# First images loaded ahead of the weights, and the second layer's weights prepared inside the second stage, in a two-layer vision tower on one core

## The chip, the core and the metric

The kernel runs on one core of one Trainium2 chip. The core has five engines with a queue of instructions each: TensorE (PE, matmuls and transposes into the eight PSUM banks), VectorE (DVE), ScalarE (ACT), GpSimd (POOL) and SyncE (SP, which here only issues DMA transfers). Engines wait for one another through semaphores, and each takes its instructions in program order. The metric is the device time of one execution in microseconds (us), lower is better.

## The reference

64 images of 3 x 224 x 224 become 196 tokens of 64 channels each, and two layers of attention and feed-forward follow. Everything is float32.

```
h = patches(x) @ L0_tok_W.T + L0_tok_b                # 16x16 patches, 196 tokens per image
h = h + attn0(layernorm(h))                           # 8 heads of width 64, one K and V, softmax over 196 tokens, Wo
h = h + moe(layernorm(h), Wg, W1, W2)                 # 8 experts, hidden 256, the best 2 by a softmax gate
h = h + attn1(layernorm(h), Wx, Wq, Wk, Wv, Wo, W1, W2)  # linear attention of rank 4, and a gelu MLP of 256
out = h + ffn1(layernorm(h), wr, w1, w2)              # the 97 best tokens of each image by a router
```

## The kernel before, in words

Images go in pairs: 32 pairs j, each 392 tokens. There are two stages with all 32 pairs in each; the tokens h of all pairs stay in SBUF between them.

**Stage one** (`body1` on every engine) does the patch projection and attn0. `run_lagged` runs iterations i, and `at(lag, step)` does a step for pair i - lag; pairs are in flight over five lags. The order of steps is written by hand in each engine's `body1`. Per pair: SP loads the six image planes (`load_x`, two images m of three colours each) into `x_sb`; POOL copies them in four `spread_x` steps into `x_px`, a view of the buffer `hid`; PE projects them (`tok_part`, 16 matmuls of w_tok against hid); ACT stores the tokens; DVE and POOL do norm a; PE makes scores, ACT exponentials, PE transposes and weighs with v; the context goes to DRAM and back through SP (`write_ctx`, `read_ctx`) because its layout changes; `out_proj` (four pieces k), `add_attention` on DVE, `h1_turn` on PE and `store_h1` on ACT add it to h. For the last pair 31 this runs in iterations 35 (`out_proj` piece 0) and 36 (pieces 1 to 3).

**Stage two** (`body2`) does the experts, the second layer and the output, again with five lags. Its first steps for a pair: DVE takes the statistics of norm m (`norm_stats`), POOL makes the scale and applies it, PE transposes (`turn_xm`), ACT and DVE split the result into a high and a low part (`hi_xm`, `lo_xm`), and PE runs the gate (`gate_mm`) and the 16 first expert matmuls (`ff1`), each followed by a relu on ACT; `turn_gate` and `spread_gate` bring the gate's weights to the experts, and `ff2` follows. PE begins stage two when all 32 pairs have been stored (`wo_added`).

**Set-up.** Ahead of both stands the preparation of the weights. 54 loads, shared between SP's and ACT's queue in turn, fill raw copies: 13 of the first layer (`w_first`), then 41 of the rest (`w_loaded`), most of them very small. Raw W1 (L0_ffn_W1) lies in `hid`, where the images are to be spread, raw W2 in `prob_t[1]`. PE transposes the first layer's weights, DVE copies or splits them out of PSUM (`start` and `finish` keep the two in step, bank by bank); then, once `w_loaded` is complete, DVE fills block-diagonal matrices (`bdq`, `bdk`, `bdv`, 20 small copies) and PE and DVE form the products of layer two (`wx`, `bfull`, `wqk`, `qb`, `kb`, `vt`, `u0` to `u3`, `b1m`). Only then does PE enter stage one. SP issues the first images behind its weight loads, and POOL waits with the first spread for the copies of W1 out of `hid`:

```
sp.wait_ge(S["zeroed"], 2)                                # after all of SP's weight loads
pool.wait_ge(S["setup_done"], idx["w1_3"] + 1)            # before POOL's body1
pe.wait_ge(S["setup_done"], len(SETUP) + 1)               # before PE's body1
pe.wait_ge(S["wo_added"], NP)                             # before PE's body2
```

Of the kernel before, what the change touches and what calls it, by code (L numbers as in the profile page):

```python
# [18 lines left out]
F32 = mybir.dt.float32  # L19
F32R = mybir.dt.float32r  # L20
ALU = mybir.AluOpType
# [3 lines left out]
C = 64  # L25
# [23 lines left out]
WO_AFTER = 3  # L49
KEPT = 5  # L50
# [40 lines left out]
def run_lagged(eng, pairs, depth, body):  # L91

    for i in range(pairs + depth):
        body(i, lambda lag, i=i: 0 <= i - lag < pairs)


def vit_tower(nc, a, out):
    B = a["x"].shape[0]
    NP = B // 2
    with ExitStack() as ctx:  # L100
# [92 lines left out]
        w1_n = hid[:, :, :, :].rearrange("p a b t -> p (a b t)")[:, 0:HCH * 2 * C].rearrange("p (q c) -> p q c", q=HCH)  # L193
        w2_n = prob_t[1][:, 0:EP * 256].rearrange("p (q n) -> p q n", q=EP)
# [51 lines left out]
        sems("w_first w_loaded consts_ready zeroed setup_mm setup_done setup_link")  # L246

        for n in NORMS:
# [24 lines left out]
                 "wx", "bfull", "wqk", "qb", "kb", "vt", "u0", "u1", "u2", "u3", "b1m"]  # L273
# [34 lines left out]
        N_FIRST = 13  # L308

        def weight_loads():  # L310
            col = lambda v: v.rearrange("(p a) -> p a", a=1)
            L = []
            L.append((wtok_n, a["L0_tok_W"]))
            for k in range(2):
                w = slice(k * C, (k + 1) * C)
                L.append((wq_n[:, :, w], a["L0_attn_Wq"].rearrange("(n o) c -> o n c", n=HEADS)))
                L.append((wv_n[:, w], a["L0_attn_Wv"]))
                L.append((wg_n[:, w], a["L0_ffn_Wg"]))
                L.append((w1_n[:, :, w], a["L0_ffn_W1"].rearrange("e (k p) c -> p (e k) c", k=2)))
                L.append((wk_dup[:, k * C:(k + 1) * C], a["L0_attn_Wk"]))  # L320
            L.append((wo_n, a["L0_attn_Wo"]))
            L.append((w2_n, a["L0_ffn_W2"].rearrange("(q r) d n -> (r d) q n", r=2)))
            assert len(L) == N_FIRST
            for k in range(2):
                L.append((tok_b[k * C:(k + 1) * C, :], col(a["L0_tok_b"])))
# [29 lines left out]
        N_LOADS = len(weight_loads())  # L355
# [1438 lines left out]
```

## Time and profile before

| | |
|---|---|
| median of 3 runs | 1891.78 us (1889.9 to 1894.56) |
| profiled execution, own time | 1893.48 us |
| its span, first to last instruction | 1891.7 us |
| PE busy | 1790.1 us (95% of the span) |
| DVE, ACT, POOL busy | 1433.2, 1322.1, 975.9 us |

The page divides the span into 40 slices of 47.3 us; stage one fills the first twenty, stage two the rest. The windows give each engine's busy time in a stretch, the timeline the instructions in order of time, and the chain the work that ended last, followed back from the end.

### The profile page before, as it was taken

What the parts mean: (1) busy time and instruction counts of PE and PEld (TensorE: products, weight loads), DVE (VectorE), ACT (ScalarE), POOL (GpSimd) and SP (SyncE); (2) the same over time, 40 slices, a digit from 0 to 9 for tenths busy, and PEclk for the clock granted to TensorE, in tenths of its full rate; (3) what the DMA queues carried; (4) which work ended last, traced back from release to release, by engine and by line L of the source; (5) the groups of instructions that cost most, each with busy time, mean ns of one, the idle gap of its engine ahead of it and who ended that gap; (6) DMA issues with size and microseconds to landing.
All of it is one profiled execution on the core that took longest, in us unless ns stands there. A gap on an engine that the chain in (4) does not pass through costs nothing.

```text
span 1891.7 us, 43012 instructions
## 1 busy us (share of the span) xinstructions
PE 1790.1 (95%) x14156; PEld 1275.7 (67%) x14156; DVE 1433.2 (76%) x4903; ACT 1322.1 (70%) x3834; POOL 975.9 (52%) x978
## 2 busy tenths in 40 slices
PE   3799999999999999999969999999999999999976
PEld 3467667666766666676646677767776777677755
DVE  5476777677677767767736888888888888888863
ACT  0476777777677777767736788887888788878852
POOL 3544554554455445445024666666656665666542
PEclk7799999999999999999989999999999999999975
DMA  8256545655654565564200000000000000000000
GB/s 112 49 108 120 112 101 111 125 99 107 122 111 102 110 125 101 105 122 95 67 25 2 3 4 6 6 6 4 6 6 6 4 5 6 6 4 6 5 5 7
DMA packets 138779, 105.19 MB, mean 56 GB/s; under 512 B 45184, under 2 KB 125888, under 8 KB 138560
## 3 DMA queue, kind: packets, MB, share of 16 engines
q1 hardware_dynamic: 131376, 101.32, 27.5%
q10 hardware_dynamic: 7184, 1.14, 0.6%
q8 instruction: 115, 1.88, 0.5%
q14 instruction: 104, 0.85, 0.1%
HBM read 70.31 MB, written 32.11 MB: 54 GB/s over the span
## 4 chain that ended last, share of the span: by engine, by line
PE 84%; DVE 9%; ACT 2%; issue 2%; ACTq 1%; DMA 1%; POOL 1%; DVEq 0%; POOLq 0%; SPq 0%
PE bank L594 66%; PE bank L756 10%; PE bank L778 3%; DVE prob_t L1423 3%; PE bank L708 2%; DVE x_parts L1303 1%; DVE n L1423 1%; ACTq L1087 1%; DVE prob L1548 1%; ACT prob L1200 1%; PE bank L875 1%; DMA br_b<-in_L_ffn_br_dram 1%; PE bank L997 0%; PE bank L931 0%; ACT prob L1105 0%
## 5 line engine op out<-in xcount | busy, mean ns | idle before, releaser
L1105 ACT ACTIVATE prob<-bank,nmax 98x196 f32<-98x196 f32 x1024 | 421.4, 435 | 62.3 <-DVE nmax L1438 60.8
L497 POOL COPY hid<-x_sb 64x1568 f32<-64x1568 f32 x128 | 392.7, 3068 | 115.1 <-DVE y_a L1423 80.8
L1189 ACT ACTIVATE hid<-bank,b_c 128x392 f32<-128x392 f32 x512 | 279.3, 584 | 107.2 <-PE bank L594 106.8
L1438 DVE TENSOR_REDUCE nmax<-bank 98x2 f32<-98x392 f32 x512 | 264.6, 558 | 99.3 <-PE bank L594 99.2
L756 PEld LDWEIGHTS bank<-ident,prob 98*98 98x98 f32 x2048 | 178.9, 128 | 70.3 <-issue 35.8
L756 PE MATMUL bank<-ident,prob 98*98 98x98 f32 x2048 | 222.4, 252 | 0.9 <-DVE prob_t L1449 0.6
L1105 ACT ACTIVATION_READ_ACCUMULATOR prob<-bank,nmax 98x1 f32 x1024 | 222.7, 217 | 0.0
L594 PE MATMUL bank<-x_a,g_sb 64*98 64x196 f32 x2048 | 216.7, 340 | 6.1 <-ACT prob L1105 2.6
L594 PEld LDWEIGHTS bank<-x_a,g_sb 64*98 64x98 f32 x2048 | 159.6, 163 | 69.4 <-issue 54.7
L594 PE MATMUL bank<-x_parts,w_hi 128*128 128x392 f32 x512 | 198.4, 387 | 0.4 <-ACT hid L1189 0.3
L594 PE MATMUL bank<-hid,w_t 128*64 128x392 f32 x1024 | 198.1, 508 | 0.6 <-ACT hid L1189 0.6
L594 PE MATMUL bank<-prob_t,v_tok 98*64 98x392 f32 x1024 | 192.4, 496 | 0.7 <-DVE ctx_sb L1303 0.7
L1116 ACT ACTIVATE prob_t<-bank 98x392 f32<-98x392 f32 x256 | 128.9, 504 | 90.2 <-PE bank L756 90.2
L453 POOL TENSOR_TENSOR ve_a<-mv_a,eps 98x4 f32<-98x4 f32 x32 | 6.4, 199 | 351.0 <-DVE mv_a L1411 351.0
L594 PE MATMUL bank<-x_parts,w_lo 128*128 128x392 f32 x512 | 175.0, 342 | 0.0
L1472 DVE COPY ctx_t<-bank 128x392 f32<-128x392 f32 x128 | 72.1, 563 | 135.0 <-PE bank L594 135.0
L520 POOL TENSOR_TENSOR prob<-prob 128x392 f32<-128x392 f32 x96 | 106.4, 1108 | 129.6 <-DVE prob L1548 122.0
L1449 DVE COPY prob_t<-bank 98x392 f32<-98x392 f32 x256 | 142.6, 557 | 6.3 <-PE bank L756 6.3
L455 POOL TENSOR_TENSOR rstd<-ve,half 98x4 f32<-98x4 f32 x128 | 133.3, 1041 | 10.0
L594 PEld LDWEIGHTS bank<-x_parts,w_hi 128*128 128x128 f32 x512 | 96.9, 189 | 52.0 <-issue 45.8
L1423 DVE TENSOR_SCALAR prob_t<-ctx_sb,mv,rstd 98x128 f32<-98x128 f32 x256 | 112.2, 496 | 1.0 <-POOL rstd L455 1.0
L594 PEld LDWEIGHTS bank<-prob_t,v_tok 98*64 98x64 f32 x1024 | 70.2, 136 | 57.7 <-issue 49.3
(237 smaller groups left out, 3737.2 us busy)
## 6 DMA issues: line engine op xcount, KB each, us to landing
x_sb<-in_x_dram SPq DMA_DIRECT2D x192, 196.0 KB, 5.8
ctx_scratch<-ctx_sb SPq DMA_DIRECT2D x128, 196.0 KB
ctx_r<-ctx_scratch SPq DMA_DIRECT2D x64, 392.0 KB, 4.2
v_scratch<-v_lin SPq DMA_DIRECT2D x32, 98.0 KB, 2.1
v_tok<-v_scratch SPq DMA_DIRECT2D x64, 49.0 KB
out_dram<-ctx_sb SPq DMA_DIRECT2D x64, 49.0 KB
hid<-in_L_ffn_W_dram SPq DMA_DIRECT2D x1, 512.0 KB
hid<-in_L_ffn_W_dram ACTq DMA_DIRECT2D x1, 512.0 KB
```

The source lines that it names most:

```text
L455: nc.gpsimd.tensor_tensor(rstd[n][:, :], ve[n][:, :], half[:, :], ALU.pow).then_inc(S[f"pow_{n}"], 1)
L497: nc.gpsimd.tensor_copy(dst, src[:, :, :, HALF_PX * half:HALF_PX * (half + 1)])\
L520: nc.gpsimd.tensor_tensor(prod[:, 0, :], prod[:, 0, :], prod[:, ep, :], ALU.add).then_inc(S["prod_sum"], 1)
L594: return nc.tensor.matmul(o, l, r, start=start, stop=stop)
L756: last = nc.tensor.transpose(bank[PT_BANK[t % 2]][0:CH, q * CH:(q + 1) * CH], p[:, 4 * hh + q, tc * CH:(tc + 1) * CH], ident[0:CH, 0:CH])
L1105: last = nc.scalar.activation(prob[c][0:CH, n * TOK:(n + 1) * TOK], bank[b][0:CH, i * TOK:(i + 1) * TOK], ACT.Exp, bias=nmax[c][:, n:n + 1 ...
L1116: nc.scalar.activation(prob_t[c][0:CH, q * 4 * CH:(q + 1) * 4 * CH], bank[6][0:CH, 0:4 * CH], ACT.Copy).then_inc(S["pt_act"], 1)
L1189: nc.scalar.activation(hid[:, ep % 2, q % 4, :], bank[q % 2][:, 0:PAIR], ACT.Relu, bias=b1_c[:, q:q + 1]).then_inc(S["relu_done"], 1)
L1423: last = V.tensor_scalar(o, x, mv[n][:, g, 0:1], rstd[n][:, g:g + 1], ALU.subtract, ALU.mult)
L1438: V.tensor_reduce(nmax[c][:, n:n + 3:2], bank[slot_banks("q", j, s // 2)[k % 2]][0:CH, 0:PAIR].rearrange("p (n t) -> p n t", n=2), AX_X, A ...
L1449: V.tensor_copy(prob_t[c][0:CH, q * 4 * CH:(q + 1) * 4 * CH], bank[1][0:CH, 0:4 * CH]).then_inc(S["pt_dve"], 1)
L1472: V.tensor_copy(ctx_t[:, :], bank[7][:, 0:4 * CH]).then_inc(S["pv_kept"], 1)
```

## The change

**Loads.** The loads are in three groups with a semaphore each: `w_first` (token weights and bias, Wq, Wk, Wv, Wo: 10 loads), `w_ffn` (W1 in three parts, Wg, W2 in two parts: 10), `w_loaded` (the other 39). SP first issues the three planes of image 0, ACT those of image 1, then each its half of the three groups. Raw W1 and W2 go into `ctx_r`, which stage one writes only later; `hid` and `prob_t[1]` hold no raw weights any more. POOL waits only for the images and for the zeroing, which moves from `x_sb` to `hid` itself; its copies are 48 partitions high instead of 64.

**Set-up.** PE enters stage one after the first layer's weights (`w2_1`). Layer two's set-up moves: DVE's 20 small copies and the splits of m1, f1 and wr to the end of stage one (`setup_bd`), the products into iteration 1 of stage two (`setup_wx`, `setup_qkv`, `setup_u`).

**Hand-over.** Iteration 0 of stage two (norm m of pair 0) stands ahead of iteration 35 of stage one, and iteration 36 (the rest of pair 31) inside iteration 1 of stage two. The condition "all pairs stored" moves behind iteration 1. Since bank 0 is then still used by stage one, `ff1` uses banks 1 and 7, and the last feed-forward bank 0.

```diff
+        spare = [ctx_r[k // 2][k % 2][:, :, :].rearrange("p k t -> p (k t)") for k in range(4)]
+        w1_in = [spare[k][:, 0:n * 128].rearrange("p (q c) -> p q c", q=n) for k, n in enumerate((6, 6, 4))]
...
+        def load_x(eng, j, m):
+
+            for ch in range(3):
+                p = IMG_ROW * m + PATCH * ch
+                src = a["x"].rearrange("(j m) c (r q) w -> j m c q r w", m=2, q=PATCH)[j, m, ch]
+                eng.dma_start(x_sb[p:p + PATCH, :, :], src).then_inc(x_ld[m], 16)
+
+        def load_weights(eng, k):
+
+            for n, loads in (("w_first", first_loads()), ("w_ffn", expert_loads()), ("w_loaded", late_loads())):
+                for dst, src in loads[k::2]:
+                    eng.dma_start(dst, src).then_inc(S[n], 16)
...
         @block.sync
         def _(sp):
+            load_x(sp, 0, 0)
...
+                load_weights(sp, 0)
...
+                        if j == 0 and k == 0:
+                            pool.wait_ge(S["pv_ready"], 4 * NP - 1)
...
-                src = x_sb[IMG_ROW * m:IMG_ROW * (m + 1), :, :].rearrange("p r (c q) -> p r c q", q=PATCH)
+                src = x_sb[IMG_ROW * m:IMG_ROW * m + 48, :, :].rearrange("p r (c q) -> p r c q", q=PATCH)
...
-            pool.wait_ge(S["setup_done"], idx["w1_3"] + 1)
+            pool.wait_ge(S["zeroed"], 2)
...
+            pe.wait_ge(S["w_ffn"], 16 * N_FFN)
             begin("wg")
...
-            pe.wait_ge(S["setup_done"], len(SETUP) + 1)
+            pe.wait_ge(S["setup_done"], idx["w2_1"] + 1)
...
-            run_lagged(pe, NP, DEPTH1, body1)
+            run_lagged(pe, NP, DEPTH1, body1, 0, NP + DEPTH1 - 2)
...
                 at(1, ff1, 0)
+                if i == 1:
+                    setup_wx()
...
                 at(1, turn_gate)
+                if i == 1:
+                    setup_qkv()
                 at(3, l1_mt)
                 at(1, ff1, 3)
+                if i == 1:
+                    setup_u()
+                    body1(NP + DEPTH1 - 1, lambda lag: lag == DEPTH1)
                 at(1, spread_gate, 0)
+                if i == 1:
+                    first_of("u")
...
+            pe.wait_ge(S["exp_done"], 16 * NP)
+            run_lagged(pe, NP, DEPTH, body2, 0, 1)
+            run_lagged(pe, NP, DEPTH1, body1, NP + DEPTH1 - 2, NP + DEPTH1 - 1)
+            pe.wait_ge(S["pt_dve"], 8 * NP)
+            pe.wait_ge(S["pt_act"], 8 * NP)
+            pe.wait_ge(S["ctx_norm"], 4 * NP)
+            run_lagged(pe, NP, DEPTH, body2, 1, 2)
             pe.wait_ge(S["wo_added"], NP)
-            run_lagged(pe, NP, DEPTH, body2)
+            run_lagged(pe, NP, DEPTH, body2, 2, NP + DEPTH)
...
+            load_x(act, 0, 1)
...
-            act.wait_ge(S["w_loaded"], 16 * (N_LOADS - N_FIRST))
+                load_weights(act, 1)
+            act.wait_ge(S["w_first"], 16 * N_FIRST)
...
-            run_lagged(dve, NP, DEPTH1, body1)
-
+            run_lagged(dve, NP, DEPTH1, body1, 0, NP + DEPTH1 - 2)
+            setup_bd()
...
-            run_lagged(dve, NP, DEPTH, body2)
+            run_lagged(dve, NP, DEPTH, body2, 0, 1)
+            run_lagged(dve, NP, DEPTH1, body1, NP + DEPTH1 - 2, NP + DEPTH1 - 1)
+            run_lagged(dve, NP, DEPTH, body2, 1, NP + DEPTH)
```

On PE, between the last attention transposes of pair 31 (ctx_t) and the first gate matmul (wg_hi), there stood in before (ctx_r with wo_t is the output projection, h_t its turn, ident with prob_t the transposes of norm m):

```order
L778 MATMUL bank<-ident,ctx_t 98x128 x4
L594 MATMUL bank<-ctx_r,wo_t 64x196 x8
L800 MATMUL bank<-ident,h_t 98x128 x2
L594 MATMUL bank<-ctx_r,wo_t 64x196 x8
L800 MATMUL bank<-ident,h_t 98x128 x2
L708 MATMUL bank<-ident,prob_t 128x98 x4
L594 MATMUL bank<-wg_hi,x_parts 98x8
```

The transposes of norm m stood behind the projections of both last pairs. At the same place of PE there stands now:

```order
L767 MATMUL bank<-ident,ctx_t 98x128 x4
L621 MATMUL bank<-ctx_r,wo_t 64x196 x2
L697 MATMUL bank<-ident,prob_t 128x98 x4
L621 MATMUL bank<-ctx_r,wo_t 64x196 x6
L789 MATMUL bank<-ident,h_t 98x128 x2
L621 MATMUL bank<-ctx_r,wo_t 64x196 x2
L621 MATMUL bank<-wg_hi,x_parts 98x8
```

They now stand ahead of three quarters of pair 30's projection and of all of pair 31's, three quarters of which have gone into the next iteration. On DVE, between pair 31's last normalise (ctx_sb) and the low part of norm m (x_parts), there stood in before:

```order
L1303 TENSOR_TENSOR ctx_sb<-bank,rsum 98x512
L1303 TENSOR_TENSOR h_t<-bank,h_t 128x196 x2
L1407 BN_STATS st_m<-h 98x6 x4
L1411 BN_AGGR mv_m<-st_m 98x2 x4
L1303 TENSOR_TENSOR x_parts<-bank,x_parts 64x392
```

The two additions of the attention (h_t) led, and the statistics of norm m followed. At the same place of DVE there stand now, behind 18 more of the small copies:

```order
L1420 COPY bdk<-k_n 32x4
L1421 COPY bdv<-v_n 32x32
L1378 TENSOR_SCALAR m_hi<-m_n,g_dup 128x256
L1379 SCALAR_TENSOR_TENSOR m_lo<-m_n,g_dup,m_hi 128x256
L1378 TENSOR_SCALAR f_hi<-f_n 128x256
L1379 SCALAR_TENSOR_TENSOR f_lo<-f_n,f_hi 128x256
L1424 CAST wr_hi<-wr_n 128x98
L1355 TENSOR_TENSOR wr_lo<-wr_n,wr_hi 128x98
L1465 BN_STATS st_m<-h 98x6 x4
L1469 BN_AGGR mv_m<-st_m 98x2 x4
L1355 TENSOR_TENSOR h_t<-bank,h_t 128x196
L1355 TENSOR_TENSOR x_parts<-bank,x_parts 64x392
```

The 26 steps of layer two stand ahead of norm m, and one addition has gone behind it. On PE in iteration 1 of stage two, around the gate's turn (comb), there stood in before (x_parts with w_hi and w_lo are `ff1`):

```order
L594 MATMUL bank<-x_parts,w_lo 128x392
L594 MATMUL bank<-x_parts,w_hi 128x392
L594 MATMUL bank<-x_parts,w_lo 128x392
L875 MATMUL bank<-ident,comb 64x98 x4
L594 MATMUL bank<-x_parts,w_hi 128x392
```

One `ff1` followed the other. At the same place of PE there stands now:

```order
L621 MATMUL bank<-x_parts,w_lo 128x392
L909 MATMUL bank<-ident,comb 64x98 x4
L621 MATMUL bank<-bdq,wx_dup 128x32 x2
L621 MATMUL bank<-bdk,wx_dup 128x32 x2
L621 MATMUL bank<-bdq,wxa 98x32 x2
L621 MATMUL bank<-wxa,bdk 32x1 x2
L621 MATMUL bank<-wxa,bdv 128x65 x2
L621 MATMUL bank<-x_parts,w_hi 128x392
```

Five groups of layer two's products have come between the gate's turn and the next `ff1`; two more `ff1` matmuls later follow wo_n with vt, pair 31's projection and its turn.

## Rows read from the trace of the kernel before

**Rows 1.** The page's slices: granted TensorE clock in tenths of full speed.

```profile
PEclk7799999999999999999989999999999999999975
```

**Rows 2.** Windows: stretch, length, busy us of PE, PEld, DVE, ACT, POOL, clock, DMA share, GB/s.

```profile
500.00:600.00 100.00, 99.75 (x892) 69.40 (x888) 69.58 (x174) 70.86 (x286) 47.55 (x21) 1.00 0.59 117
...
2.00:13.30 11.30, 0.01 (x1) 0.01 (x1) 6.53 (x11) 0.00 (x0) 2.80 (x8) 1.00 1.19 217
33.00:38.00 5.00, 0.00 (x0) 0.00 (x0) 4.97 (x6) 0.00 (x0) 4.87 (x2) 0.50 0.91 120
```

**Rows 3.** Chain that ended last, first 100 us: start us, us, what.

```profile
21.00 10.62 DMA br_b<-in_L_ffn_br_dram
32.68 2.87 DVE bdq L1366
40.30 3.91 PE bank L594 x20
44.68 2.00 PE bank L594 x17
```

**Rows 4.** Timeline of the start: start us, us, engine, line, operation, out<-in, idle before.

```profile
13.29 1.90 PE L605 MATMUL bank<-ident,prob 64*48 64x64 f32 x16 [13.29 <-DMA prob_t<-in_L_ffn_W_dram]
19.18 0.27 PE L621 MATMUL bank<-ident,wg_n 8*128 8x8 f32 x1
25.83 1.28 DVE L1358 COPY w_t<-bank 128x512 f32<-128x512 f32 x2
26.55 12.04 POOL L497 COPY hid<-x_sb 64x1568 f32<-64x1568 f32 x4 [21.23 <-DVE w_t L1358]
48.80 4.38 PE L594 MATMUL bank<-hid,w_tok 128*64 128x196 f32 x32 [2.14 <-DVE wr_lo L1303]
...
125.81 2.87 PE L594 MATMUL bank<-hid,w_tok 128*64 128x196 f32 x32
```

**Rows 5.** Timeline of the hand-over from stage one to stage two.

```profile
949.61 0.69 DVE L1303 TENSOR_TENSOR ctx_sb<-bank,rsum 98x512 f32<-98x512 f32 x1 [0.79 <-PE bank L778]
955.92 2.41 PE L594 MATMUL bank<-ctx_r,wo_t 128*64 128x196 f32 x16 [4.04 <-DMA ctx_r<-ctx_scratch]
958.64 0.59 DVE L1407 BATCH_NORM_STATS2 st_m<-h 98x6 f32<-98x64 f32 x4
959.49 0.38 ACT L1136 ACTIVATE h<-bank 98x256 f32<-98x256 f32 x1 [7.18 <-PE bank L800]
959.73 0.20 POOL L453 TENSOR_TENSOR ve_m<-mv_m,eps 98x4 f32<-98x4 f32 x1 [54.31 <-DVE mv_m L1411]
963.12 0.89 PE L708 MATMUL bank<-ident,prob_t 98*128 98x98 f32 x4 [3.67 <-POOL prob_t L477]
965.20 0.33 PE L594 MATMUL bank<-wg_hi,x_parts 128*98 128x8 f32 x1 [1.19 <-DVE x_parts L1303]
```

**Rows 6.** Timeline of layer two's set-up at the start.

```profile
31.66 0.47 PE L639 MATMUL bank<-ident,wx_n 64*128 64x64 f32 x2 [6.91 <-DMA br_b<-in_L_ffn_br_dram]
31.93 0.95 PE L594 MATMUL bank<-ln1b,wx_n 64*128 64x1 f32 x4
38.77 0.17 DVE L1366 COPY bdq<-q_n 32x4 f32<-32x4 f32 x1
...
39.07 0.17 DVE L1368 COPY bdv<-v_n 32x32 f32<-32x32 f32 x1
45.38 1.12 DVE L1387 TENSOR_SCALAR u_w<-bank,g_aug 65x128 f32<-65x128 f32 x4 [0.85 <-PE bank L594]
46.78 0.34 DVE L1326 TENSOR_SCALAR m_hi<-m_n,g_dup 128x256 fp32r<-128x256 f32 x1
48.46 0.26 DVE L1303 TENSOR_TENSOR wr_lo<-wr_n,wr_hi 128x98 fp32r<-128x98 f32 x1
```

**Rows 7.** Windows of the first iteration of stage two, columns as in Rows 2.

```profile
964.00:970.00 6.00, 4.76 (x18) 3.56 (x17) 3.60 (x18) 2.43 (x6) 0.75 (x2) 0.50 0.00 0
970.00:976.00 6.00, 6.00 (x30) 3.30 (x32) 1.25 (x5) 4.33 (x9) 2.35 (x4) 0.99 0.01 3
```

More of the change, by code:

```diff
@@ L88, in end, with run_lagged @@
         assert self.k == self.n, (self.k, self.n)
-def run_lagged(eng, pairs, depth, body):
-    for i in range(pairs + depth):
+def run_lagged(eng, pairs, depth, body, first=0, end=None):
+    for i in range(first, pairs + depth if end is None else end):
         body(i, lambda lag, i=i: 0 <= i - lag < pairs)
@@ L996, in l3_wi @@
                 for g in range(G):
-                    last = nc.tensor.transpose(bank[7][0:CH, 400 + g:401 + g], w_b[0:1, g_cols(g)], ident[0:1, 0:1])
+                    last = nc.tensor.transpose(bank[0][0:CH, 400 + g:401 + g], w_b[0:1, g_cols(g)], ident[0:1, 0:1])
                 last.then_inc(S["l3_wi"], 1)
@@ L1014, in turn_l3 @@
                 at_least(pe, S["l3_t"], j)
[L1015 removed]
+                turn_norm(flat(x4), bank[0], "ln_6", j, "l3_xt")
             def l1_qm(j):
@@ new lines, in setup_wx @@
+            def setup_wx():
+                start("wx")
+                wx_t = bank[5][:, 0:2 * C].rearrange("p (k c) -> p k c", k=2)
+                zero.mark(V.tensor_copy(wx_dup[:, :, 0:C], wx_t))
+                zero.mark(V.tensor_copy(wx_dup[:, :, C:2 * C], wx_t))
+                finish(V.tensor_copy(wxa[:, :, 0:C], wx_t))
+                start("bfull")
+                zero.mark(tt(m1_bias[:, :], bank[6][:, 2:4], mb1_c[:, :], ALU.add))
+                finish(tt(wxa[:, :, C], bank[6][:, 0:2], bx_c[:, :], ALU.add))
@@ new lines, in setup_qkv @@
+            def setup_qkv():
+                start("wqk")
+                finish(split(wqk_hi[:, :], wqk_lo[:, :], bank[5][:, 0:64], g1_dup[:, 0:1]))
+                start("qb")
+                finish(V.tensor_copy(q_bias[:, :], bank[6][0:CH, 0:32]))
+                start("kb")
+                finish(V.tensor_copy(k_bias[:, :], bank[2][0:32, 0:1]))
+                start("vt")
+                finish(V.tensor_copy(vt[:, :, :], bank[3][:, 0:2 * (C + 1)].rearrange("p (k c) -> p k c", k=2)))
@@ L1400, in ln_stats, with setup_u @@
+            def setup_u():
+                start("u")
+                for i in range(4):
+                    last = V.tensor_scalar(u_w[:, i::4, :],
+                                           bank[(5, 6, 2, 3)[i]][0:C + 1, 0:2 * C].rearrange("p (k o) -> p k o", k=2),
+                                           g1_aug[:, 0:1], None, ALU.mult)
+                    if i < 3:
+                        zero.mark(last)
+                finish(last)
             def ln_stats(n, j, src, ready, ready_at):
@@ L1666, in store_w_i @@
             def store_w_i(j):
-                store(j, w_i[:, :], bank[7][0:CH, 400:404], "l3_wi", "l3_wis")
+                store(j, w_i[:, :], bank[0][0:CH, 400:404], "l3_wi", "l3_wis")
             def add_fx(j):
```

234 lines of the change are left out of this document (110 added, 124 removed).

## The prediction

> **What bounds the kernel now.** I read the page's slices first, then the windows by stage, then the chain that ended last and the timeline at the two places the change touches. The slices show a granted TensorE clock near full from the third slice on, with three weak spots: the start, the hand-over in the middle, the end [rows 1]. The windows show why only these count: in the body of stage one PE is busy 99.75 of 100 us at full clock [rows 2], so whatever moves the first matmul of stage one moves everything behind it by as much, and nothing on POOL, ACT or the DMA queues inside stage one is worth anything.
>
> The chain at the start runs through the weight loads up to the landing of br_b, the very last weight, then through small DVE copies and the matmuls that prepare layer two; only at 48.80 does the first token matmul run, released by wr_lo, the last DVE step of that preparation [rows 3, 4]. What the first token matmul needs in substance is older: the four POOL copies that spread the images end at 26.55 + 12.04 = 38.6, the expert weights are finished on DVE at 25.83 + 1.28 = 27.1 [rows 4]. The reader is to see two delays on top of each other: layer two's set-up (38.6 to 48.8), and the spread itself, which begins late because the images are loaded last and its target holds W1.
>
> **The start, step by step.** The sum is made against the profiled execution (1893.48 us). Six image loads of 196 KB, 1.204 MB, now go ahead of the weights, three on SP and three on ACT. *What they cost the weights*: one image moved alone in a stretch of 5 us at a mean 120 GB/s with a DMA share of 0.91, where the weights at full load showed 1.19 and 217 GB/s [rows 2]. So an image takes 0.91/1.19 x 5 = 3.8 to 5.0 us; I take 4.0, the two 8.0. The bounds are 5.5 (both written side by side at 217 GB/s) and 10.0 (120 GB/s over the whole stretch). I stay near one after another since the same 16 engines serve both queues, and no row shows images faster. Loading begins at about 2 us, so the images land near 10.
>
> POOL then spreads: 10 + 12.04 = 22. The narrower copies (48 partitions for 64) have the same 1568 elements each; I take no change, and a quarter less would not matter since POOL is not what comes last. The zeroing memset has the same shape as before and lies ahead of that landing.
>
> The weights up to W2 landed at 13.29; 8.0 later is 21.3 [rows 4]. The first group (token, Wq, Wk, Wv, Wo) lands earlier, and its PE and DVE work (13.29 to 19.18, 5.9 us) fits into the wait for the experts. From the first expert transpose (19.18) to the end of the last DVE copy (27.1) took 7.9; so the experts are ready at 21.3 + 7.9 = 29.2, seven after the spread, and the first token matmul runs at 29.3. **Gain 48.8 - 29.3 = 19.5** (bounds 17.5 and 22.0). What is late next is the expert preparation, not the images; were the images' cover gone, each us of it would cost one.
>
> *Clock*: the token matmuls took 4.38 us there and 2.87 in the body of stage one [rows 4]; the expert transposes on PE now end only a DVE copy or two before them, so most may run at the upper level: between 0 and 1.5, I take 1.0 more.
>
> The queues moved past: SP sends 30 weight loads after three images before it can send the next pair's images; those need room only freed by the spread at 16 to 22, so nothing waits. ACT sends its loads first and then waits for w_first instead of the last weight, which is earlier. The bank swap (0 and 1 to 1 and 7; 7 to 0) changes no instruction; taken at nothing.
>
> A rule speaks against the first move. The Trainium skill, page "SBUF — State Buffer", section "Door 1: The DMA port swizzle", says that a transfer to 16 partitions reaches four of sixteen ports (104 GB/s there), and the section on two DMAs to both halves that they serialise. By it the images would take 11.6 us and the gain would be 15.9. The trace's 120 GB/s is above that figure, so the sum goes by the row.
>
> **The hand-over, step by step, on the clock of before.** DVE ends the last normalise at 949.61 + 0.69 = 950.3 [rows 5]. Now 20 small copies follow: five start 0.075 apart [rows 6], so 1.6 us; then the splits, 46.78 to 48.72, 1.94 [rows 6]; 953.85. From the statistics of norm m to its transposes took 963.12 - 958.64 = 4.48 [rows 5]: 958.3. Behind that wait on PE's queue stand the rest of pair 30's projection and its turn, and behind those everything of stage two; in before PE did pair 30's part at once. The transposes take 0.89 (959.2), three quarters of a 2.41 us projection 1.8 (961.0), add, turn and store from that projection's end (955.92 + 2.41 = 958.33) to 959.49 + 0.38, which is 1.54 (962.55), and hi and lo part 965.20 - 963.12 - 0.89 = 1.19: the gate matmul at 963.75 instead of 965.20, **1.45 gained**. POOL's new wait for the last weighings is met long before; POOL itself had been idle for 54.31 us there [rows 5].
>
> Then PE meets the set-up inside pair 0's iteration. At half clock it takes 0.47 + 0.95 for wx [rows 6], 3.91 for q, k and v, 2.00 for u and b1m [rows 3]. The clock in before was 0.50 from 964 to 970 and 0.99 after [rows 7]; so I put wx and b1m (2.4) at half, the other 4.9 at full (2.5). Pair 31's projection at full: 0.9. The u copies on DVE (1.12 [rows 6]) and the add and turn behind them (1.16) are exposed but for that projection: 1.4. Sum 7.2, less about 1.1 of waits for relu that PE had there anyway (busy 4.76 of 6 us [rows 7]): 6.1. **Net cost 6.1 - 1.45 = 4.6.** Bounds: nothing left over (-1.5, all hidden behind ACT's relus) and everything at half clock (8).
>
> **Sum**: 1893.5 - 19.5 - 1.0 + 4.6 = 1877.6. The median of the runs is 1.7 below the profiled execution: 1876.
>
> **Rivals.**
> *Less gain, 0.17.* The images hold the weights up for 10.0 us (gain 17.5), no clock is gained, and the set-up runs at half clock (8): 1893.5 - 17.5 + 8 = 1884, on the median 1882. For it: the hand-over's clock row of 0.50, and that DVE's set-up now stands ahead of norm m. Against: PE has more work there than before, so the clock should rise no later. By the figure of the Trainium skill's SBUF page alone (15.9 for 19.5) the time would be 1879.5, inside this case.
> *More gain, 0.18.* The two images move side by side (22.0 gained, 1.5 of clock) and the set-up costs the hand-over nothing: 1893.5 - 23.5 = 1870, on the median 1868; with part of it 1865 to 1871. For it: the loads come from two queues to different partitions. Against: the same engines carry both.
> *The images come no earlier in effect, 0.03.* If the first token matmul still waited for a late load, or the spread got slower on 48 partitions, the time would stay at 1886 to 1897. Against: no wait in the changed order names a late load before the hand-over.
> *Slower, 0.02.* While POOL copied, one of layer two's small DVE copies took 2.87 us instead of 0.17 [rows 3, 6]. The 20 copies now stand at the end of stage one, ahead of norm m. If POOL were copying there, each blocked one would cost 2.9 on the path; from 6 blocked copies (15.9 / 2.9) the gain is gone, with ten the kernel stands at 1876 + 29 = 1905. Against: POOL's 54.31 idle us there.
>
> **How the numbers follow.** Forecast (1871 to 1880): 0.60; less gain 0.17, more 0.18, no effect 0.03, slower 0.02. The range leaves out the ends of the two middle rivals: 1868 to 1883. About 0.3%, 5.7 us, is what a measurement of this kernel can tell from no change: faster 0.95, same 0.03, slower 0.02.
>
> **What would show it.** First token matmul near 29, released by the last w_t copy on DVE; images' spread from 10 to 22; experts' transposes from about 21. At the hand-over: DVE's copies 0.08 apart directly behind the last normalise, PE idle some 8 us before norm m's transposes, then the gate matmul 14 us after that normalise began; about 5 us more than before until the first spread of the gate. A token matmul released by a POOL copy, copies of 2.9 us at the hand-over, or image loads landing after 13 would make the prediction wrong.

## The result, and the profile after

The changed kernel took 1883.2 us (median of 4 runs, 1880.19 to 1884.79) beside 1891.86 us for the kernel before on the same chip: a ratio of 0.995, 95% interval 0.9937 to 0.9962. It is 8.7 us faster where 15.9 were forecast (1876): above the forecast's 1871 to 1880, at the upper edge of the range of 1868 to 1883, and beside the 1882 of the "less gain" rival. The profiled execution took 1884.7 us with a span of 1882.9, against 1893.48 and 1891.7.

The start went much as worked out. Timeline of the changed kernel, the rows that answer to [rows 4]; columns: start us, length us, engine, line, operation, out<-in, idle time before it and what ended it:

```profile
10.37 12.07 POOL L524 COPY hid<-x_sb 48x1568 f32<-48x1568 f32 x4 [5.06 <-DMA x_sb<-in_x_dram]
...
22.24 0.27 PE L649 MATMUL bank<-ident,wg_n 8*128 8x8 f32 x1 [1.27 <-DMA ctx_r<-in_L_ffn_W_dram]
...
28.89 1.28 DVE L1410 COPY w_t<-bank 128x512 f32<-128x512 f32 x2
...
30.22 4.56 PE L621 MATMUL bank<-hid,w_tok 128*64 128x196 f32 x32 [2.46 <-DVE w_t L1410]
```

The images land at 10.37, the spread ends at 22.44, and the first token matmul runs at 30.22 instead of 48.80, released by the last copy of the expert weights: 18.58 us earlier. Stage one carries that through: its last normalise stands at 931.41 instead of 949.61 [rows 5], 18.2 earlier.

The hand-over gave half of it back. Its timeline, the rows that answer to [rows 5] and [rows 3, 6]:

```profile
931.41 0.69 DVE L1355 TENSOR_TENSOR ctx_sb<-bank,rsum 98x512 f32<-98x512 f32 x1 [0.79 <-PE bank L767]
932.02 0.15 DVE L1419 COPY bdq<-q_n 32x4 f32<-32x4 f32 x1
...
935.96 0.60 DVE L1465 BATCH_NORM_STATS2 st_m<-h 98x6 f32<-98x64 f32 x4
...
940.44 0.89 PE L697 MATMUL bank<-ident,prob_t 98*128 98x98 f32 x4 [8.64 <-POOL prob_t L504]
...
946.16 0.30 PE L621 MATMUL bank<-wg_hi,x_parts 128*98 128x8 f32 x1
...
954.90 0.95 PE L621 MATMUL bank<-bdq,wx_dup 128*128 128x32 f32 x4
...
960.73 2.23 PE L621 MATMUL bank<-ctx_r,wo_t 128*64 128x196 f32 x12
...
963.77 0.44 PE L621 MATMUL bank<-comb_t,pick_r 64*128 64x392 f32 x1
```

From the last normalise to the gate matmul it is 14.75 us (before: 949.61 to 965.20, 15.59). From the gate matmul to the first spread of the gate (the last row) it is 17.61 us; before it was 7.25 (965.20 to 972.45). The whole hand-over is thus 32.36 us instead of 22.84, 9.5 longer, and 18.2 - 9.5 = 8.7 is what is left.

Windows of the changed kernel, the rows that answer to [rows 2, 7]; columns: stretch, length, busy us of PE, PEld, DVE, ACT, POOL, granted clock, DMA share, GB/s:

```profile
500.00:600.00 100.00, 99.68 (x880) 68.09 (x876) 72.47 (x183) 72.18 (x292) 54.18 (x24) 1.00 0.57 107
...
936.00:940.00 4.00, 0.00 (x0) 0.00 (x0) 0.94 (x8) 0.00 (x0) 2.71 (x5) 0.50 0.29 90
940.00:946.00 6.00, 4.54 (x22) 2.42 (x22) 0.91 (x2) 0.77 (x2) 0.29 (x1) 0.50 0.01 3
...
946.00:961.00 15.00, 14.91 (x78) 12.87 (x78) 5.88 (x32) 5.30 (x10) 3.08 (x5) 0.50 0.00 0
...
962.00:963.00 1.00, 0.95 (x6) 0.24 (x2) 0.02 (x1) 0.00 (x0) 0.00 (x0) 0.58 0.00 0
963.00:964.00 1.00, 0.58 (x3) 0.35 (x3) 0.36 (x1) 0.12 (x1) 0.00 (x0) 1.00 0.00 0
```

PE is idle from 932 to 940.4, busy with short pauses up to 946, and then nearly without a pause (14.91 of 15 us); from 936 on the granted clock reads 0.50. It is back within the microsecond from 962 to 963, some 16 us behind the gate matmul. Before, it was back some 5 us behind it [rows 7].

### The profile page after: what moved, and what is told of

Its sections match the earlier page's. It is cut to its first block, busy times and chain, and to the rows that moved or that the text cites. A ratio compares the mean times of both kernels' runs of the same rounds, so it can differ in the third digit from the quotient of the medians.

```text
span 1882.9 us, 43018 instructions
## 1 busy us (share of the span) xinstructions
PE 1792.4 (95%) x14156; PEld 1275.9 (68%) x14156; DVE 1427.0 (76%) x4903; ACT 1321.6 (70%) x3834; POOL 974.9 (52%) x978
## 4 chain that ended last, share of the span: by engine, by line
PE 86%; DVE 9%; ACT 2%; issue 2%; SPq 1%; POOL 1%; DMA 0%; POOLq 0%; DVEq 0%; ACTq 0%
PE bank L621 67%; PE bank L745 11%; PE bank L767 3%; DVE prob_t L1481 3%; PE bank L697 2%; DVE n L1481 1%; DVE x_parts L1355 1%; DVE prob L1606 1%; ACT prob L1250 1%; SPq L383 1%; PE bank L909 1%; PE bank L1031 0%; PE bank L965 0%; DMA ctx_r<-in_L_ffn_W_dram 0%; PE bank L789 0%
## 5 line engine op out<-in xcount | busy, mean ns | idle before, releaser
L524 POOL COPY hid<-x_sb 48x1568 f32<-48x1568 f32 x128 | 392.5, 3067 | 99.0 <-DVE y_a L1481 80.9
```

The source lines that it names most:

```text
L524: nc.gpsimd.tensor_copy(dst, src[:, :, :, HALF_PX * half:HALF_PX * (half + 1)])\
```

## The experiments

Theory A: the start has two delays on top of each other (late images, layer two's set-up), and the hand-over cost more than forecast because PE idles 8.64 us there and then does the set-up at half clock, with other work queued behind it. Rivals: the hand-over is a chain of hand-shakes whose length has nothing to do with the clock (B), or the narrow set-up matmuls hold the clock down themselves (C). The table has the hand-over of every profiled execution (us; times from the timelines, differences worked out), and the time of the runs against the kernel before on the same chip. The table ends at the first spread of the gate for a reason: from there to the end the code is in substance the same everywhere, but the profiled executions took 915.2 us (e_x2) to 922.5 (e_warm), the others 917.4 to 919.3, with 72 and 95 us of it at half clock in those two (worked out from windows of 10 us). A few microseconds of a span can thus come from stage two alone:

| kernel | first token matmul | last normalise | normalise to gate | gate to spread | ratio to before, interval |
|---|---|---|---|---|---|
| before | 48.80 | 949.61 | 15.59 | 7.25 | 1 |
| changed | 30.22 | 931.41 | 14.75 | 17.61 | 0.995, 0.9937 to 0.9962 |
| e_img_last | 43.09 | 944.89 | 14.77 | 17.49 | 1.0018, 1.0009 to 1.0028 |
| e_img_only | 43.33 | 943.96 | 10.81 | 9.65 | 0.996, 0.9946 to 0.9973 |
| e_bd_late | 29.57 | 929.32 | 10.96 | 17.37 | 0.993, 0.9915 to 0.9945 |
| e_warm | 30.13 | 930.64 | 14.71 | 14.28 | 0.994, 0.9925 to 0.9955 |
| e_warm2 | 29.88 | 930.92 | 13.10 | 13.12 | 0.9941, 0.9916 to 0.9967 |
| e_seq | 30.18 | 929.90 | 15.39 | 7.27 | 0.9901, 0.9884 to 0.9917 |
| e_setup_gap | 28.94 | 930.17 | 9.99 | 8.01 | 0.9878, 0.9863 to 0.9893 |
| e_tok_early | 22.75 | 927.63 | 14.76 | 13.79 | 0.9937, 0.9918 to 0.9957 |
| e_both | 22.82 | 924.80 | 14.95 | 6.15 | 0.9866, 0.9847 to 0.9886 |
| e_x2 | 22.77 | 924.41 | 15.12 | 6.14 | 0.9842, 0.9829 to 0.9856 |

### One part alone: the images last again (e_img_last)

```diff
-            load_x(sp, 0, 0)
             with nc.allow_non_contiguous_dma(reason="bias vectors, a few kB in all"):
                 load_weights(sp, 0)
+            load_x(sp, 0, 0)
```

The same on ACT's queue for image 1.

> The changed kernel with the first pair's images loaded behind all weights again, everything else as changed. Theory A (at the start two independent delays were taken away, the set-up and the late images): the images land near 26 as in the kernel before, the spread ends near 38.6, the first token matmul runs there on PE instead of 30.2, and the time is 8 us above the changed kernel's, 1891, about that of the kernel before; the expert weights land about 9 us earlier than 22.2 without any effect. Rival B (most of the gain is the set-up that left the start, and the images' place matters little since the copies on POOL could start as soon as both are in): the time rises by 3 at most, to 1886.

1897.24 us, a little slower than the kernel before (1893.59 there; 0.2%, the interval clear of 1). Its start:

```profile
30.93 12.01 POOL L524 COPY hid<-x_sb 48x1568 f32<-48x1568 f32 x4 [25.61 <-DMA x_sb<-in_x_dram]
...
43.09 5.10 PE L621 MATMUL bank<-hid,w_tok 128*64 128x196 f32 x32 [24.89 <-POOL hid L524]
```

The mechanism is A's, the size is not: the images landed at 30.9, not 26, so the first token matmul ran at 43.1, not 38.6. (SP gets to them only at 21.57, behind all its weight loads.) B's 3 us at most is out. The run says more than it was meant to: with the set-up moved and the images left where they were, the start gains 48.80 - 43.09 = 5.71 us, the hand-over loses 9.4, and the kernel is slower than before.

### The other part alone: the set-up back at the start (e_img_only)

```diff
             pe.wait_ge(S["setup_done"], idx["w2_1"] + 1)
...
+            setup_wx()
+            setup_qkv()
+            setup_u()
+            first_of("u")
```

This stands ahead of PE's `body1`, and on DVE likewise, `setup_bd` first. The calls in `body2` and behind stage one go.

> The changed kernel with layer two's set-up back at the start, ahead of the first token matmul, as in the kernel before; images first and the begin of stage two as changed. It prices the set-up's move. Theory A (the move gains at the start what lies between the late weights' landing and the set-up's end, and pays it back in the hand-over): the last weights land at 31.0 as in the run with the set-up in the first iteration; the DVE copies (3.9), the wx copies (1.3), q, k and v on PE (4.1) and u (0.7 and 1.1) follow without POOL's spread in their way, so the first token matmul runs at 42 to 43 instead of 30.2; the hand-over from last normalise to first spread of the gate is about 22 instead of 32.4 us; time within 3 us of the changed kernel's, so the move of the set-up is worth next to nothing as it was made. Rival B (the set-up takes as long at the start as in the kernel before, whose first token matmul ran at 48.8): first token matmul near 48, time 5 to 7 above the changed kernel, about 1889 to 1891.

1885.54 us, 0.996 of before: not to be told from the changed kernel's 0.995. Its start and hand-over:

```profile
32.00 0.16 DVE L1416 COPY bdq<-q_n 32x4 f32<-32x4 f32 x1 [2.04 <-DMA br_b<-in_L_ffn_br_dram]
...
41.34 0.74 PE L621 MATMUL bank<-wo_n,vt 32*65 32x64 f32 x16 [0.48 <-DVE vt L1443]
...
43.33 4.42 PE L621 MATMUL bank<-hid,w_tok 128*64 128x196 f32 x32 [1.25 <-DVE u_w L1448]
...
954.77 0.29 PE L621 MATMUL bank<-wg_hi,x_parts 128*98 128x8 f32 x1
...
964.42 0.44 PE L621 MATMUL bank<-comb_t,pick_r 64*128 64x392 f32 x1
```

```profile
954.00:960.00 6.00, 5.88 (x22) 4.06 (x20) 3.99 (x20) 2.42 (x6) 1.21 (x2) 0.50 0.00 0
960.00:961.00 1.00, 1.00 (x5) 0.72 (x4) 0.23 (x2) 0.55 (x2) 0.84 (x3) 0.50 0.00 0
961.00:962.00 1.00, 1.00 (x8) 0.84 (x7) 0.00 (x0) 0.93 (x3) 1.00 (x2) 0.86 0.00 0
962.00:970.00 8.00, 7.53 (x42) 3.88 (x43) 1.61 (x3) 4.03 (x9) 0.21 (x2) 1.00 0.01 2
```

As A said, within about 1.5 us. Without the set-up in it, the hand-over with stage two begun early is 20.46 us, 2.4 shorter than before; with the set-up in it 32.36. So the set-up as it was moved gains 43.33 - 30.22 = 13.1 us at the start and costs 32.36 - 20.46 = 11.9 in the hand-over. And the clock, here too at 0.50 behind PE's idle gap, is back some 6.5 us behind the gate matmul, not 16.

### DVE's share of the set-up behind norm m (e_bd_late)

```diff
             run_lagged(dve, NP, DEPTH1, body1, 0, NP + DEPTH1 - 2)
-            setup_bd()
...
             run_lagged(dve, NP, DEPTH, body2, 0, 1)
+            setup_bd()
```

> The changed kernel with DVE's 20 small copies and six splits of layer two's weights moved behind norm m's statistics of pair 0 (from 932.0 to 936.0 they stood ahead of them). Theory A: norm m is all that PE waits for there, so its statistics begin at 932.1, its transposes at 936.6 and the gate matmul at 942.3, all 3.9 us earlier; the copies run while POOL works on norm m; the time falls by 3 to 4, to 1879 to 1880. Rival B (the small copies now meet POOL's work on norm m and wait for it, 2.87 us each where one was blocked in the kernel before): the copies last 15 us or more and the time rises to 1890.

1879.67 us. Norm m's statistics follow the last normalise at once, and the gate matmul comes 10.96 us behind it instead of 14.75: 3.8 earlier, A's 3.9. The copies met POOL's work on norm m, and B's blocking was small:

```profile
929.92 0.60 DVE L1465 BATCH_NORM_STATS2 st_m<-h 98x6 f32<-98x64 f32 x4
...
932.47 0.59 DVE L1419 COPY bdq<-q_n 32x4 f32<-32x4 f32 x1
...
940.28 0.30 PE L621 MATMUL bank<-wg_hi,x_parts 128*98 128x8 f32 x1
...
957.65 0.44 PE L621 MATMUL bank<-comb_t,pick_r 64*128 64x392 f32 x1
```

One of 20 took 0.59 instead of 0.15, none 2.87. The ratio's interval overlaps the changed kernel's, so the time alone does not show the gain; the timeline does. PE's idle gap shrank from 8.64 to 4.78, and still the stretch behind the gate took 17.37 us: a shorter gap alone doesn't bring the clock back.

### Keeping PE busy in the gap (e_warm, e_warm2)

```diff
             pe.wait_ge(S["exp_done"], 16 * NP)
+            for n in range(16):
+                mm(bank[2][:, :], w1_hi[:, 0, :], w1_hi[:, 0:4, :].rearrange("p q n -> p (q n)"))
             run_lagged(pe, NP, DEPTH, body2, 0, 1)
```

The product is read by nobody; in e_warm2 there are 34.

> The changed kernel plus 16 matmuls on PE that nobody reads (128 x 512, bank 2, about 0.45 us each), put ahead of norm m's first transposes, where PE idled 8.64 us. Theory A (the hand-over lost 9.5 us instead of 4.6 because PE idled and its granted clock stayed at 0.50 from 936 to 960): the clock in 940 to 960 reads near 1.00, the first projection of pair 30 behind the transposes takes about 1.2 us instead of 2.23, layer two's set-up on PE about 3.7 instead of 7.3, and the first spread of the gate comes 4 to 6 us earlier (959 instead of 963.8); time 1877 to 1879. Rival B (the hand-over is a chain of hand-shakes between PE, DVE and ACT, whose length does not depend on PE's clock): the clock may read higher, but the spread of the gate stays within 1 us of 963.8 and the time at 1882 to 1884.

> The changed kernel with 34 instead of 16 idle matmuls on PE in the gap ahead of norm m (the 16 took 3.92 us, 0.245 each, and left 4.71 us idle; the clock read 0.69 and then 0.50, and rose near 954 instead of 960). 34 fill the gap to about 939.3. Theory A (PE's idle gap is what keeps the granted clock down behind it): the clock reads 0.9 to 1.00 from 936 to 960, the projection behind norm m's transposes takes 1.2 instead of 2.23 us, from gate matmul to first spread of the gate 11 to 13 us instead of 17.6 (14.3 with 16), and the kernel stands 5 to 7 us below the changed one. Rival C (the clock falls with layer two's narrow matmuls themselves, whatever stood ahead of them): the clock is up until the gate matmul and falls again at the set-up; from gate matmul to spread of the gate stays at 14 us or more, gain 2 to 4.

e_warm took 1880.67 us (before 1893.59 there). Its 16 matmuls were over after 3.92 us, so the gap was filled by half only, and the clock fell all the same: A's clock near 1.00 from 940 on did not come, it read 0.50 from 938 up to about 954.6. That is some 9 us behind the gate matmul instead of 16, and the spread came 4.1 us earlier than in the changed kernel (959.63), so B's "within 1 us" is out too. e_warm2 filled that gap. Windows of e_warm2:

```profile
931.00:944.00 13.00, 10.92 (x60) 7.86 (x57) 6.12 (x37) 0.77 (x2) 3.01 (x5) 1.00 0.17 48
...
941.00:944.00 3.00, 1.55 (x14) 0.61 (x11) 0.93 (x2) 0.77 (x2) 0.00 (x0) 1.00 0.00 0
944.00:945.00 1.00, 0.98 (x9) 1.00 (x10) 0.12 (x1) 0.00 (x0) 0.00 (x0) 0.92 0.00 0
945.00:946.00 1.00, 1.00 (x4) 0.72 (x3) 0.90 (x5) 0.38 (x1) 0.00 (x0) 0.50 0.00 0
946.00:951.00 5.00, 4.97 (x18) 4.12 (x18) 3.48 (x21) 2.15 (x6) 1.32 (x3) 0.50 0.00 0
951.00:952.00 1.00, 1.00 (x8) 0.81 (x8) 0.07 (x1) 0.93 (x2) 0.92 (x2) 0.67 0.00 0
952.00:958.00 6.00, 5.54 (x60) 4.16 (x60) 2.47 (x10) 2.37 (x6) 0.83 (x2) 1.00 0.01 3
```

The clock stayed at 1.00 through norm m and the projection (1.22 us instead of 2.23), which brought the gate matmul 1.65 us nearer: so far A. Then it fell between 944 and 945, during the gate's eight narrow matmuls and before any of the set-up, and came back between 951 and 952. That is neither A's clock of 0.9 and more throughout nor C's fall at the set-up. But the filler closed only the first gap: behind norm m's transposes PE waited again, for pair 30's add and store and for the split, and was busy for only 1.55 of the 3 us before the gate. So this run does not test a PE that was busy throughout. Nor does a pause alone say when the clock falls: in e_seq PE was busy for 0.32 of the 2 us from 970 to 972, and the clock read 1.00 there and behind it. Nor can the 13.12 us behind the gate be booked on the filler: e_tok_early, below, has none and shows 13.79. The runs of e_warm2 lay between 1874.03 and 1887.81, too far apart to tell it from the changed kernel.

### The same set-up in PE's idle gap (e_seq)

```diff
             pe.wait_ge(S["exp_done"], 16 * NP)
+            pe.wait_ge(S["pt_dve"], 8 * NP)
+            pe.wait_ge(S["pt_act"], 8 * NP)
+            body1(NP + DEPTH1 - 2, lambda lag: lag == DEPTH1)
+            setup_wx()
             run_lagged(pe, NP, DEPTH, body2, 0, 1)
+            setup_qkv()
+            body1(NP + DEPTH1 - 2, lambda lag: lag == DEPTH1 - 1)
+            for k in (1, 2, 3):
+                out_proj(NP - 1, k)
+            setup_u()
+            h1_turn(NP - 1)
```

The two `body1` calls are the rest of pair 30's projection and the first piece of pair 31's. DVE's order there is norm m's statistics, the add of pair 30, `setup_bd`, `setup_wx`, `lo_xm(0)`, `setup_qkv`, the add of pair 31, `setup_u`; ACT stores pair 31 behind `hi_xm(0)`.

> The changed kernel with the same set-up of layer two, but put into PE's idle time between the last projection and norm m instead of inside pair 0's iteration; norm m's statistics go ahead of DVE's small copies, and the rest of pair 30's and all of pair 31's projection ahead of the gate matmul. Theory A (the set-up is dear only where other work waits behind it; PE idles 8.64 us there): the gate matmul at about 947 (946.16 before), the first spread of the gate 7.3 us behind it at 954 instead of 963.8, time 1873 to 1876. Rival B (the set-up's own chain, PE to DVE to PE three times, is the cost wherever it stands): the gate matmul moves to 953 or later, time 1880 to 1884.

1873.65 us, 0.9901 of before, clearly below the changed kernel.

```profile
930.51 0.60 DVE L1465 BATCH_NORM_STATS2 st_m<-h 98x6 f32<-98x64 f32 x4
...
934.97 0.56 PE L697 MATMUL bank<-ident,prob_t 98*128 98x98 f32 x4 [1.62 <-POOL prob_t L504]
...
937.67 1.03 PE L621 MATMUL bank<-bdq,wx_dup 128*128 128x32 f32 x4 [2.14 <-DVE wxa L1355]
...
945.29 0.35 PE L621 MATMUL bank<-wg_hi,x_parts 128*98 128x8 f32 x1
...
952.56 0.45 PE L621 MATMUL bank<-comb_t,pick_r 64*128 64x392 f32 x1
```

Every item of the set-up is still there, at a clock of 0.50 from 938 to 950, but the hand-over takes 22.66 us instead of 32.36. A's figures (gate at 947, spread at 954) hold; B is out: the chain of hand-shakes does not cost 10 us wherever it stands. Not all of the 9.7 us is the set-up's place, since the order of norm m and of the projections changed too: without any set-up in the hand-over it takes 20.46 us in the changed kernel's order (e_img_only) and 18.00 in this one (e_setup_gap, next), so the order is 2.5 of it and the place 7.2.

### The set-up in the first iteration's idle time (e_setup_gap)

On e_seq's order, the set-up stands behind the first token matmuls: on PE `setup_wx` ahead of `h0_turn(0)`, `setup_qkv` behind it, `setup_u` behind `g_mm(0, 0)`; on DVE `setup_bd` and `setup_wx` ahead of norm a's statistics, the rest behind its apply and `store_v`; banks 4 and 7 instead of 2 and 3.

> The kernel with the hand-over's order of the run before (statistics of norm m first, projections ahead of the gate matmul), and the set-up of layer two taken out of the hand-over and put into the first iteration of stage one, where PE idles behind the first token matmul (34.8 to 48.8). It shows what the set-up still costs in the hand-over when it stands in PE's idle time, and whether the start hides it. Theory A (14 us of idle PE at the start hide it, the hand-over is then bound by norm m): start 0.7 to 2 us longer (first scores at 49.5 to 51), gate matmul at 938 to 940 after the last normalise at 930, against 945.3; time 4 to 6 below the run with the set-up at the hand-over. Rival B (at the start the set-up stands in the chain from token matmul to scores, its DVE copies above all): first scores at 54 or later, and no gain over that run.

1868.63 us, 0.9878 of before. The start paid nothing that the traces show: from first token matmul to first scores 47.51 - 28.94 = 18.57 us, and 48.79 - 30.22 = 18.57 in the changed kernel. To the last normalise it is 901.2 us in both (899.7 to 901.2 in the five traces with the changed kernel's start).

```profile
31.01 0.16 DVE L1421 COPY bdq<-q_n 32x4 f32<-32x4 f32 x1 [2.13 <-DMA br_b<-in_L_ffn_br_dram]
...
940.16 0.35 PE L621 MATMUL bank<-wg_hi,x_parts 128*98 128x8 f32 x1
...
948.17 0.45 PE L621 MATMUL bank<-comb_t,pick_r 64*128 64x392 f32 x1
```

The gate comes 10 us behind the last normalise, the spread 18. So the set-up had still cost 22.66 - 18.00 = 4.7 us in e_seq's gap, and nothing here that could be told. A's 4 to 6 us hold (the intervals of the two ratios overlap by a little).

### The expert weights behind the first token matmuls (e_tok_early), and both (e_both)

```diff
                 at(1, tok_part, 6, 8)
+                if i == 1:
+                    expert_wg()
+                    expert_w1(0)
+                    expert_w1(1)
...
                 at(1, h0_turn)
+                if i == 1:
+                    expert_w1(2)
+                    expert_w1(3)
+                    expert_w2(0)
+                    expert_w2(1)
```

DVE's splits and copies stand between norm a's steps, and the seven preparations are dealt to other banks.

> The changed kernel with the expert weights' preparation (transposes on PE, splits and copies on DVE) moved behind the first pair's token matmuls, into PE's idle time of the first iteration. It costs what the expert weights' late landing (22.2) cost. Theory A (the expert weights, not the images, were late next): the first token matmul runs at 22.5, when the spread ends, instead of 30.2, the scores of the first pair 5 to 7.5 us earlier than 48.8, time 5 to 7.5 below the changed kernel. Rival B (what is late next is the second pair's images, which SP sends only behind its weight loads, at 29.1, and the second spread with them): the first token matmul is earlier, but the second pair's token matmuls (55.9) move by 3 at most, and so does the time.

> The kernel with the set-up in PE's idle time at the hand-over, and the expert weights' preparation behind the first token matmuls. The two lie at different ends of stage one, so their gains should add: 10.4 (measured, set-up alone) and what the other run shows, 5 to 7.5 by theory A, up to 3 by rival B: 1866 to 1868 by A, 1870 to 1873 by B.

e_tok_early took 1880.42 us, 0.9937 of before, an interval that overlaps the changed kernel's.

```profile
22.75 4.25 PE L622 MATMUL bank<-hid,w_tok 128*64 128x196 f32 x32 [1.91 <-POOL hid L526]
...
38.02 12.16 POOL L526 COPY hid<-x_sb 48x1568 f32<-48x1568 f32 x4 [6.27 <-DMA x_sb<-in_x_dram]
...
50.23 5.49 PE L622 MATMUL bank<-hid,w_tok 128*64 128x196 f32 x32 [4.88 <-POOL hid L526]
```

The first token matmul runs when the spread ends, at 22.75, as A says; but the second spread then waits 6.27 us for the second pair's images and the second token matmuls 4.88 for the spread, as B says; they come 5.7 us earlier, though, more than B's 3. Of 7.5 us, 3.8 arrive at the last normalise (927.63). Of the rest of this execution's low span (1873.9, 9.0 us below the changed kernel's) another 3.8 lie in the hand-over and 1.4 in stage two, both with the changed kernel's own code. In the hand-over it is 13.79 us behind the gate instead of 17.61, because the clock was back 8 us behind the gate (942.39) and not 16:

```profile
942.00:950.00 8.00, 7.90 (x31) 6.47 (x30) 4.61 (x25) 2.46 (x5) 1.27 (x2) 0.50 0.00 0
950.00:951.00 1.00, 1.00 (x9) 0.81 (x7) 0.19 (x1) 0.87 (x2) 0.84 (x3) 0.70 0.00 0
951.00:956.00 5.00, 4.53 (x55) 3.71 (x53) 2.47 (x10) 1.75 (x4) 0.96 (x2) 1.00 0.00 0
```

e_both took 1865.75 us (before 1891.43 there), 0.9866: the last normalise 5.1 us earlier than in e_seq, the hand-over 1.6 shorter. It is 6.6 us below e_seq by the ratios and lies at A's sum (1866 to 1868), but not for A's reason alone: only part of the gain at the start arrived, and the shorter hand-over, in e_seq's code, was not in the sum (its clock was back at about 938.8, ahead of the gate matmul at 939.75; in e_seq it was back 5 us behind it).

### The second pair's images ahead of layer two's weights (e_x2)

```diff
+                if n == "w_loaded" and k == 0:
+                    for m in range(2):
+                        eng.wait_ge(S["x_spread"], 2 + 2 * m)
+                        load_x(eng, 1, m)
```

This is on SP's queue, on top of e_both; SP's later sending of images then begins with the third pair.

> The kernel with the set-up in PE's idle time at the hand-over and the expert weights behind the first token matmuls (1865.75), and SP sends the second pair's images ahead of layer two's weights, as soon as the first spread has read their places, instead of behind 15 of these loads at 28.9. Theory A (POOL's second spread waited 4.48 us for these images and the second token matmuls 0.3 for the spread): the images land by 30, the spread runs from 34 instead of 37.2, the second token matmuls at about 46.5 to 48 instead of 49.4, time 1 to 3 below, 1863 to 1865. Rival B (PE's own chain through the first scores, on a clock of 0.50 from 40 to 50, sets the second token matmuls): spread earlier, token matmuls within 0.5 of 49.4, time within 1 of 1865.75.

1862.67 us (before 1893.3 there), 0.9842, the lowest time here; its interval overlaps e_both's.

```profile
34.28 12.19 POOL L530 COPY hid<-x_sb 48x1568 f32<-48x1568 f32 x4 [1.62 <-DVE y_a L1504]
...
49.00 3.99 PE L626 MATMUL bank<-hid,w_tok 128*64 128x196 f32 x32
```

The second spread no longer waits for its images and starts 2.9 us earlier, but the second token matmuls move from 49.40 to 49.00 only: B. PE's chain through the first scores sets them by then. The time would fit A (1863 to 1865) better than B (within 1 of 1865.75), but not through this edit: of the 4.2 us between the profiled spans (1865.1 and 1860.9) only 0.2 stand at the first spread of the gate, and the other 4.0 arose in stage two, where the code is the same.

## Why the prediction was right in kind and too high in gain

**What bounds the kernel.** Right. PE is busy 99.68 of 100 us in stage one, and what the start gained stood 18.2 us at its end.

**The images' price for the weights.** 8.0 was taken (bounds 5.5 and 10.0); the first transpose of the expert weights runs at 22.24 where the first weights had been transposed at 13.29 [rows 4]: 8.95. An estimate by the figure of the Trainium skill, page "SBUF — State Buffer", section "Door 1: The DMA port swizzle" (104 GB/s for a transfer to 16 partitions), is 11.6; the trace's 8.95 lies below it. From there to the last copy 7.93 against 7.9. Where the wait lies the chain of waits shows:

```profile
7.35 6.74 SPq L383
14.13 8.06 DMA ctx_r<-in_L_ffn_W_dram
```

One of the expert weights' loads took 6.74 us in SP's queue at its issue, and 8.06 from there to landing, so the issue stands in the path beside the transfer. With the images last (e_img_last) the same five loads took 3.26 us to issue, and 9.83 here.

**The start's sum.** First token matmul at 30.22 for 29.3: a gain of 18.6 for 19.5. What was called late next, the expert weights, was late next, and e_tok_early took that away: 22.75, the spread's end, for the 22 of the sum.

**The clock at the token matmuls.** 1.0 us of gain was put in; they took 4.56 against 4.38 [rows 4], so 0.2 of loss. A small miss: the clock was expected to be mostly at its upper level there, and read 0.66 on average from 30 to 35.

**The hand-over up to the gate matmul.** DVE's set-up ahead of norm m was put at 3.54 and took 3.86 (932.10 to 935.96), the gate came 14.75 us behind the last normalise where 14.14 were worked out: 0.84 gained for 1.45. e_bd_late and e_img_only bear out that this set-up was the price there (3.8 and 3.9 us).

**The set-up inside iteration 1: the term that failed.** It was put at 6.1 us net, with the wx part at half clock and "the other 4.9 at full (2.5)", because in before the clock rose some 5 us behind the gate [rows 7]. Measured: 17.61 - 7.25 = 10.4. The part without the set-up was sized about rightly: e_img_only, which has only pair 31's projection, add and turn in that place, shows 9.65 - 7.25 = 2.4, where 0.9 and 1.4 had been put (the 1.4 with the u copies in it). So 8.0 of the 10.4 are the set-up, where 3.8 remained of the 6.1. The sentence against the "less gain" rival, that the clock should rise no later since PE has more work, was the wrong step: the clock stayed at 0.50 for some 16 us behind the gate with the set-up (17.4 to 17.6 us to the spread in three of the four traces that have this code and no filler ahead of it), and came back after some 6.5 us without it. That the clock is the size of the miss, the same code shows: in e_tok_early, where it was back 8 us behind the gate, the stretch took 13.79 us, and 13.79 - 7.25 = 6.5 is close to the 6.1 of the sum. So 17.61 - 13.79 = 3.8 of the 4.3 us that were missed (10.4 for 6.1) are the clock. What happened is in the main the "less gain" rival, which had been given 0.17: no clock gained at the start and the whole set-up at half clock. It had a hand-over 8 us longer; 9.5 were measured, with the weights held up by less than it assumed (8.95 for 10.0).

**The sum.** 18.6 - 0.2 - 9.5 = 8.9 by these terms; the spans differ by 8.8. Against 15.9 that is 0.9 from the weights, 1.2 from the token matmuls' clock and 4.9 from the hand-over.

**The other rivals.** No image landed late and no token matmul waited for POOL. The 20 copies ran 0.07 to 0.20 apart at the hand-over, none blocked, 1.9 us in all for 1.6; with POOL working on norm m in e_bd_late the longest took 0.59, so the 2.87 of [rows 3] is not the price beside every work of POOL. What was not forecast is that neither part is worth much alone: images first with the set-up left at the start gives 0.996, the set-up moved with the images left gives 1.0018. At the start the two delays lie side by side, 43.09 and 43.33 alone, 30.22 together.

**What stays open.** Why the clock stayed down for some 16 us behind the gate in three traces with the same code and only 8 in a fourth (9 and 7.6 in the two with a filler ahead). In all six the set-up's first q products begin 7.8 to 8.7 us behind the gate matmul; where the clock was back about then, it stayed at 1.00 through the narrow matmuls that followed (951 to 956 in e_tok_early), and otherwise it came back only behind the last of them. So they did not bring a high clock down; whether they held a low one down, by their width or by their place in time, no run separates. Open too is what made the clock fall in e_warm2. The changed kernel's own four runs lie in two pairs: 1880.19 and 1881.7 us at a mean clock of 0.967, 1884.7 and 1884.79 at 0.965 and 0.964. The Trainium skill, page "TensorE: Matmul & The Clock Gate", section "Part 1: The HAM clock gate (the "warmup" mystery)", says of a kernel's start that the number of matmuls ahead of the clock's rise varies from run to run of one kernel. The 13.79 and 17.6 us, for the same code at another place, are of that kind.

## What to carry to other kernels

Work that is taken off a start is not free where it is put: price it at the clock and behind the waits of the new place, and look for a place where its engine idles anyway. Here the same set-up cost 11.9 us as it was moved (3.9 ahead of norm m and 8.0 among the gate's work), 4.7 in PE's idle gap before the gate, and nothing that could be told behind the first token matmuls. The price also depends on the clock that the new place happens to get: 13.79 or 17.6 us for the same code. Two delays that lie side by side show no gain until both are gone, so an edit is to be judged together with what is late next.

## What the runs showed of the hardware that was not expected

- A PE that is busy 14.91 of 15 us can stay at a granted clock of 0.50 all that time (946 to 961 in the changed kernel), while other work, after a gap of 4.70 us, had 1.00 back some 6.5 us behind the gate matmul (e_img_only). The changed kernel's code after a gap of 4.78 us had it back after 16 (e_bd_late).
- Matmuls that nobody reads kept the clock at 1.00 through the gap they filled and up to 944 (e_warm2). It then read 0.50 from 945 to 951, with PE busy 5.97 of those 6 us, behind 3 us in which PE had been busy for 1.55.
- The same four narrow matmuls of the set-up (128x32) took 0.95 and 1.04 us at 0.50 (changed kernel, from 954.90) and 0.56 and 0.61 at the upper level (e_tok_early, from 950.88), so half the clock is nearly twice the time for them.
- The issue of one transfer on SP's queue can itself take 6.74 us (an expert weights' load, behind the images and the first layer's loads); what it waited for no row says.
